# Attention scores from three stacked bf16 parts of queries and keys, in a four-layer transformer kernel on one core

### What does this kernel compute?

```python
x = x + _L1_xattn_ref(_layernorm(x), ctx_1024, ctx_1024, Wq, Wk, Wv, bq, bk, bv, Wo, bo)

def _L1_xattn_ref(query, key, value, Wq, Wk, Wv, bq, bk, bv, Wo, bo):
    q = query @ Wq.T + bq
    k = key @ Wk.T + bk
    v = value @ Wv.T + bv
    q = q.reshape(B, Tq, H, hd).transpose(0, 2, 1, 3)      # H = 16, hd = 8
    k = k.reshape(B, Tk, H, hd).transpose(0, 2, 1, 3)
    v = v.reshape(B, Tk, H, hd).transpose(0, 2, 1, 3)
    scores = jnp.einsum('bhqd,bhkd->bhqk', q, k) / jnp.sqrt(jnp.float32(hd))
    attn = jax.nn.softmax(scores, axis=-1)
    out = jnp.einsum('bhqk,bhkd->bhqd', attn, v)
    out = out.transpose(0, 2, 1, 3).reshape(B, Tq, E)
    return out @ Wo.T + bo
```

### Which lines change?

Queries and keys are split into three bf16 parts each (a value rounded to bf16, the rest rounded, the rest of that). GpSimd makes the parts of a group of four tiles in four operations of 128x512. SyncE stores them in DRAM (`c.thirds`) and loads them back by eight DMAs per group and side, so that the 32 rows of a row group hold four slots of eight features of one head. `SLOTS` names the part in each slot: with half 0 a matmul sums the four products of the two larger parts, with half 1 the four products with a smaller part. Scores for the maxima use half 0 only, turned scores both halves. Each job is now 4 (scores) or 8 (turned scores) bf16 matmuls of 32 rows by 128 columns in place of one in fp32, one for each head; a fill begins with the first half of the turned scores of both jobs, and the scores for the maxima go with the second half. The rings of three groups replace `qbd` and `kbd`. The copies on VectorE and GpSimd are gone. Each projection block makes the parts for three jobs of group and side; the attention block makes the rest. Weights of the value and output projections are permuted on the host to match the new order of heads, and two inputs of the masks are loaded into a buffer that is free at that time.

```diff
+class Thirds:
+
+
+    QUERY, KEY = 0, 1
+    RING, OPS = 3, 4
+    SLOTS = (((0, 0, 1, 1), (0, 2, 1, 2)), ((0, 1, 0, 1), (2, 0, 2, 1)))
+    EARLY = 3
+
+    def __init__(self, nc, c, layer, own):
+        self.layer = layer
+        self.jobs = [(self.KEY, 0), (self.KEY, 1), (self.QUERY, 0), (self.QUERY, 1)]
+        self.jobs += [(side, g) for g in range(2, NG) for side in (self.KEY, self.QUERY)]
+        self.made, *self.stored = semaphores(nc, c, f"t{layer}", "made st0 st1")
+        landed = semaphores(nc, c, f"t{layer}", "q0 q1 q2 k0 k1 k2")
+        self.landed = (landed[0:3], landed[3:6])
+        self.rings = tuple(scratch(nc, own, f"t{layer}", dict(
+            q=([P, self.RING, 2, 4, GN], BF16), k=([P, self.RING, 2, 4, GN], BF16))))
+        spare = c.gates.rearrange("p t e -> p (t e)")
+        self.pieces = spare[:, 0:3 * GN].bitcast(BF16).rearrange("p (b s n) -> p b s n", b=2, s=3)
+        self.rest = spare[:, 3 * GN:4 * GN]
+
+
+def thirds_first(nc, c, s, pool, n):
+
+    side, g = s.jobs[n]
+    whole = (c.qT, c.keys[s.layer])[side][:, g * GN:(g + 1) * GN]
+    if n >= 2:
+        pool.wait_ge(s.stored[n % 2], 16 * (n // 2))
+    nc.gpsimd.tensor_copy(s.pieces[:, n % 2, 0, :], whole).then_inc(s.made, 1)
+    pool.wait_ge(s.made, s.OPS * n + 1)
+    nc.gpsimd.tensor_tensor(s.rest, whole, s.pieces[:, n % 2, 0, :], ALU.subtract).then_inc(s.made, 1)
+
+
+def thirds_rest(nc, c, s, pool, n):
+
+    pool.wait_ge(s.made, s.OPS * n + 2)
+    nc.gpsimd.tensor_copy(s.pieces[:, n % 2, 1, :], s.rest).then_inc(s.made, 1)
+    pool.wait_ge(s.made, s.OPS * n + 3)
+    nc.gpsimd.tensor_tensor(s.pieces[:, n % 2, 2, :], s.rest, s.pieces[:, n % 2, 1, :],
+                            ALU.subtract).then_inc(s.made, 1)
+
+
+def thirds_sync(nc, c, s, sp, n, turned_jobs=None):
+
+    side, g = s.jobs[n]
+    table = c.thirds[side][:, :, g * GN:(g + 1) * GN]
+    sp.wait_ge(s.made, s.OPS * (n + 1))
+    sp.dma_start(table, s.pieces[:, n % 2]).then_inc(s.stored[n % 2], 16)
+    sp.wait_ge(s.stored[n % 2], 16 * (n // 2 + 1))
+    if g >= s.RING:
+        sp.wait_ge(turned_jobs, 4 * GT * (g - s.RING + 1))
+    spread = table.rearrange("(j m) s n -> m j s n", j=4)
+    for half in range(2):
+        for k in range(4):
+            sp.dma_start(s.rings[side][k::4, g % s.RING, half], spread[:, :, s.SLOTS[side][half][k], :]
+                         ).then_inc(s.landed[side][g % s.RING], 16)
 def project(nc, c, layer, own):
...
-    c.qbd, c.kbd = scratch(nc, own, f"h{layer}", dict(qbd=([P, 2, 4, GN], F32), kbd=([P, 2, 4, GN], F32)))
+    c.pieces = thirds = Thirds(nc, c, layer, own)
...
+        @block.sync
+        def _(sp):
+            for n in range(thirds.EARLY):
+                thirds_sync(nc, c, thirds, sp, n)
+
+        @block.gpsimd
+        def _(pool):
+            for n in range(thirds.EARLY):
+                if n == 2:
+                    pool.wait_ge(q_ready, 1)
+                thirds_first(nc, c, thirds, pool, n)
+                thirds_rest(nc, c, thirds, pool, n)
...
-            def expand(wide_of, of):
-                for j in range(4):
-                    nc.vector.tensor_scalar(wide_of[:, 0, j, :], of[:, cols(0)], c.head_of[:, j:j + 1], None, ALU.mult)
...
-            expand(c.kbd, c.keys[layer])
-            dve.wait_ge(q_ready, 1)
-            expand(c.qbd, c.qT)
 def attend(nc, c, layer, own):
...
+        @block.sync
+        def _(sp):
+            for n in range(thirds.EARLY, len(thirds.jobs)):
+                thirds_sync(nc, c, thirds, sp, n, st_psum)
+
         @block.tensor
         def _(pe):
 
-            def score_heads(t, n):
-                job, r = 4 * t + n, rows(SCORE_ROWS[n])
-                if n == 0 and t % GT == 0 and t >= GT:
-                    pe.wait_ge(keys_wide, t // GT)
-                if job >= 3:
+            def score_head(t, n, j):
+                job, r, g = 4 * t + n, rows(SCORE_ROWS[n]), t // GT
+                if n == 0 and j == 0 and t % GT == 0:
+                    for landed in thirds.landed:
+                        pe.wait_ge(landed[g % 3], 16 * 8 * (g // 3 + 1))
+                if j == 0 and job >= 3:
                     pe.wait_ge(maxed, job - 2)
-                return nc.tensor.matmul(score_bank[job % 3], c.qT[r, tokens(t)], c.kbd[r, t // GT % 2, :, within(t)],
-                                        start=True, stop=not masked)
-
-            def turned_heads(t, n):
-                job, r = 4 * t + n, rows(TURNED_ROWS[n])
-                if n == 0 and t % GT == 0 and t >= GT:
-                    pe.wait_ge(queries_wide, t // GT)
-                if job >= 3:
+                return nc.tensor.matmul(score_bank[job % 3][:, j * P:(j + 1) * P], queries[r, g % 3, 0, j, within(t)],
+                                        keys[r, g % 3, 0, j, within(t)], start=j == 0, stop=not masked and j == 3)
+
+            def turned_head(t, n, j, half):
+                job, r, g = 4 * t + n, rows(TURNED_ROWS[n]), t // GT
+                if j == 0 and half == 0 and job >= 3:
                     pe.wait_ge(exp_ready, job - 2)
-                nc.tensor.matmul(turned_bank[job % 3], c.keys[layer][r, tokens(t)], c.qbd[r, t // GT % 2, :, within(t)],
-                                 start=True, stop=False)
+                nc.tensor.matmul(turned_bank[job % 3][:, j * P:(j + 1) * P], keys[r, g % 3, half, j, within(t)],
+                                 queries[r, g % 3, half, j, within(t)], start=half == 0 and j == 0,
+                                 stop=False)
...
             def fill(s, st, half):
 
                 jobs = (2 * half, 2 * half + 1)
-                for n in jobs:
-                    if live(s):
-                        last = score_heads(s, n)
-                        if not masked:
-                            last.then_inc(scores, 1)
-                    if live(st):
-                        turned_heads(st, n)
+                if live(st):
+                    for j in range(4):
+                        for n in jobs:
+                            turned_head(st, n, j, 0)
+                for j in range(4):
+                    for n in jobs:
+                        if live(st):
+                            turned_head(st, n, j, 1)
+                        if live(s):
+                            last = score_head(s, n, j)
+                            if j == 3 and not masked:
+                                last.then_inc(scores, 1)
                 if masked:
...
-            def expand(g, k):
-
-                if not 1 <= g < NG:
-                    return
-                wide, of, freed, ready = ((c.kbd, c.keys[layer], scores, keys_wide), (c.qbd, c.qT, st_psum, queries_wide))[k // 2]
-                if k % 2 == 0 and g >= 2:
-                    pool.wait_ge(freed, 4 * GT * (g - 1))
-                for j in (2 * (k % 2), 2 * (k % 2) + 1):
-                    last = nc.gpsimd.tensor_scalar(wide[:, g % 2, j, :], of[:, g * GN:(g + 1) * GN],
-                                                   c.head_of[:, j:j + 1], 1.0, ALU.mult, ALU.mult)
-                if k % 2 == 1:
-                    last.then_inc(ready, 1)
-
+            thirds_first(nc, c, thirds, pool, thirds.EARLY)
+            thirds_rest(nc, c, thirds, pool, thirds.EARLY)
             for i in range(NT + 2):
                 parts(i - 1)
                 spread_values(i - 2)
-                expand(i // GT + 1, i % GT)
+                n = thirds.EARLY + 1 + i // 2
+                if n < len(thirds.jobs):
+                    (thirds_rest if i % 2 else thirds_first)(nc, c, thirds, pool, n)
```

More of the change, by code:

```diff
@@ L377, in attend @@
     causal, masked = layer == 0, layer in (0, 2)
-    (keys_wide, queries_wide, scores, maxed, hi_ready, parts_ready, mt_psum, mt_ready, st_psum, exp_ready, vx_ready,
+    (scores, maxed, hi_ready, parts_ready, mt_psum, mt_ready, st_psum, exp_ready, vx_ready,
      pv_psum, pv_ready, back_psum, rd_ready, n_ready, at_psum, at_ready, y_psum, bo_added, x_ready,
@@ L381, in attend @@
         nc, c, f"a{layer}",
-        "kx qx s max hi parts mtp mt st exp vx pvp pv back rd n atp at y bo x bn link")
+        "s max hi parts mtp mt st exp vx pvp pv back rd n atp at y bo x bn link")
     wo = c.wa[:, layer, 3, :]
@@ L392, in attend @@
     SCORE_ROWS, TURNED_ROWS = (0, 1, 2, 3), (2, 3, 0, 1)
+    thirds = c.pieces
+    queries, keys = thirds.rings
     def live(t):
@@ L1827, in convert_masks @@
 def convert_masks(nc, c):
-    nc.vector.tensor_copy(c.ident_rows[:], c.ident_rows_in[:])
+    nc.vector.tensor_copy(c.ident_rows[:], c.ident_rows_in)
     for side in range(2):
@@ L1840, in setup @@
         nc, c, "su", "first load clear stats link zero bvw bvp late")
-    c.ident_rows_in, c.umask = scratch(nc, c.ctx, "late", dict(identr=([P, 4, P], F32), umask=([P, 2, 4, P], U8)))
+    late = c.values[3].rearrange("p t f -> p (t f)")
+    c.ident_rows_in = late[:, 0:4 * P].rearrange("p (s f) -> p s f", s=4)
```

(15 more changed lines are left out.)

### What did one profiled run look like?

How to read it: one execution, slowest core, us unless ns; L and a number is a source line. 1 busy time by engine, 2 the same in 40 slices (tenths; PEclk the granted TensorE clock), 3 DMA queues, 4 the chain that set the end, 5 groups by cost and what they waited for, 6 DMA issues and landing times. The chain is left out here.

```text
span 1438.6 us, 36709 instructions
## 1 busy us (share of the span) xinstructions
PE 1194.4 (83%) x13655; PEld 798.7 (56%) x13663; DVE 872.6 (61%) x2226; ACT 662.0 (46%) x1633; POOL 475.8 (33%) x965
## 2 busy tenths in 40 slices
PE   7999997999899988799649999984799995486640
PEld 4566665566466656499625555543366655354430
DVE  4577766455678865633454555546678865893335
ACT  4265665222466664166432444442466666252210
POOL 0254520100155510534223343300155520167860
PEclk9699999999899998899868999997799995695555
DMA  6000001910000003123100000001000003403337
GB/s 196 1 3 3 3 3 34 279 52 1 1 2 3 3 9 126 46 84 95 56 17 1 3 3 2 3 5 56 0 2 3 3 2 101 168 38 55 52 40 292
DMA packets 70666, 66.43 MB, mean 46 GB/s; under 512 B 10656, under 2 KB 63968, under 8 KB 69728
## 3 DMA queue, kind: packets, MB, share of 16 engines
q1 hardware_dynamic: 62304, 54.67, 11.7%
q0 software_dynamic: 8192, 9.45, 3.5%
HBM read 39.65 MB, written 24.43 MB: 45 GB/s over the span
## 5 line engine op out<-in xcount | busy, mean ns | idle before, releaser
L531 DVE TENSOR_REDUCE a_m<-psum 128x4 f32<-128x512 f32 x512 | 329.7, 686 | 197.7 <-PE psum L434 87.0
L573 ACT ACTIVATE a_pt<-psum 128x512 f32<-128x512 f32 x512 | 294.2, 600 | 268.5 <-PE psum L462 268.5
L418 PE MATMUL psum<-h_kbd,v_sb 32*128 32x512 f32 x1024 | 317.4, 673 | 14.4 <-PEq L249 11.4
L427 PE MATMUL psum<-h_qbd,k_T 32*128 32x512 f32 x768 | 231.6, 658 | 0.0
L471 PE MATMUL psum<-a_pt,v_x 128*32 128x128 f32 x4096 | 139.2, 277 | 1.0 <-ACT a_at L601 1.0
L618 POOL CAST max_parts<-a_m 128x16 bf16<-128x16 f32 x128 | 25.3, 198 | 339.6 <-DVE a_m L531 339.6
L462 PEld LDWEIGHTS psum<-a_mt,minus_sb 32*128 32x128 bf16 x2048 | 86.4, 94 | 84.2 <-issue 69.5
L418 PEld LDWEIGHTS psum<-h_kbd,v_sb 32*128 32x128 f32 x1024 | 90.5, 192 | 64.9 <-issue 37.1
L471 PEld LDWEIGHTS psum<-a_pt,v_x 128*32 128x32 f32 x4096 | 104.6, 110 | 14.8 <-issue 1.8
L462 PE MATMUL psum<-a_mt,minus_sb 32*128 32x128 bf16 x2048 | 109.4, 216 | 0.0
L642 POOL TENSOR_SCALAR h_kbd<-k_T,head_of 128x512 f32<-128x512 f32 x84 | 57.3, 695 | 132.1 <-SPq L403 132.1
(11 more groups left out here) (282 smaller groups left out, 2459.8 us busy)
## 6 DMA issues: line engine op xcount, KB each, us to landing
sum_rows<-zero_row SPq DMA_DIRECT2D x1, 8448.0 KB, 37.3
end_sums<-sum_rows SPq DMA_DIRECT2D x16, 512.0 KB, 9.7
w_up<-in_f_up SPq DMA_DIRECT2D x1, 4096.0 KB, 18.1
slots_x<-zero_row SPq DMA_DIRECT2D x2, 1536.0 KB, 9.9
e_xb<-slots_x SPq DMA_DIRECT2D x48, 64.0 KB
slots_y<-e_y SPq DMA_DIRECT2D x48, 64.0 KB
w_w<-in_f_w SPq DMA_DIRECT2D x1, 2064.0 KB, 9.0
ctx_T<-in_ctxT SPq DMA_DIRECT2D x4, 512.0 KB, 6.0
```

Source lines behind the costliest of these rows:

```text
L418: return nc.tensor.matmul(score_bank[job % 3], c.qT[r, tokens(t)], c.kbd[r, t // GT % 2, :, within(t)], start=True, stop=not masked)
L427: nc.tensor.matmul(turned_bank[job % 3], c.keys[layer][r, tokens(t)], c.qbd[r, t // GT % 2, :, within(t)], start=True, stop=False)
L531: nc.vector.reduce_max(m[:, t % 2, 4 * r:4 * r + 4], score_bank[job % 3].rearrange("p (h k) -> p h k", h=4), AX).then_inc(maxed, 1)
L573: nc.scalar.activation(pt[:, t % 2, 4 * r:4 * r + 4, :].rearrange("p h q -> p (h q)"), turned_bank[job % 3], ACT.Exp, scale=scale).then_in ...
```

### How long did it take before?

| | |
|---|---|
| median of 3 runs | 1438.79 us (1437.41 to 1440.62) |
| profiled execution: its span | 1438.6 us |
| busy, whole span | TensorE 1194.4, VectorE 872.6, ScalarE 662.0, GpSimd 475.8 us |
| L531, maxima on VectorE | 512 of 686 ns |
| L573, exponentials on ScalarE | 512 of 600 ns |
| L418, L427, fp32 score matmuls (two records each) | 1024 records each, 673 and about 657 ns |
| L642, GpSimd's copies | 196 of 693 to 695 ns |
| attention of layer 2, from 800 to 880 us | 53 maxima in 80 us, 6.0 us a tile |
| attention of layer 3, from 1080 to 1160 us | 75 maxima in 80 us, 4.3 us a tile |

### What was predicted before the run?

TensorE was taken to bound all four attention stages. Gains of 64 x 0.57 + 32 x 0.7 + 32 x 0.8 = 84 us, less 4 us for starts, gave 1359 us, range 1325 to 1402.

### What happened to the run time?

Faster: a run takes 0.55% less time than it did.

The changed kernel takes 1429.75 us (median of 7 runs, 1428.03 to 1438.07) where the kernel before takes 1439.87 us in the same runs: a ratio of 0.9945, 95% interval 0.9925 to 0.9966. The forecast was 1359 us. The sign is right and the size is not: of the 80 us forecast 10 arrived by the two medians, 8 by the ratio.

A forecast was written before the change was run, and what follows sets the result against it.

The forecast's parts named there:

- The bound on TensorE before: All four attention stages before the change: TensorE bounds them, busy for the whole of the stretch in layer 1.
- The price of a fill: TensorE, turned and plain scores: 0.56 us instead of 0.96, so 0.80 us less for a tile with two fills.
- VectorE level with TensorE: Layers 1 and 3: VectorE 3.51 and TensorE 3.52 us a tile, coupled by three banks; 3.75 us taken, gain 0.57.
- Layer 0: Layer 0's attention: from 4.57 to about 3.9 us a tile, a gain of 0.7 us.
- The starts, the second wrong term: Starts, where the first parts go through DRAM: 4 us kept back in all.
- The step that failed: Parts' way through DRAM: 4 us kept back for starts, no term for it in the steady state.
- The sum: Attentions: 64 x 0.57 + 32 x 0.7 + 32 x 0.8 = 84 us gained, with 4 us kept back.
- GpSimd: GpSimd swaps two multiplications for one conversion and one subtraction, about 2.0 against 1.4 us; fits at 3.0 us a tile.
- The way to slower that I named: Layers 0, 1, 3: conversion and subtraction over 2 us each, GpSimd sets 5 us a tile, about 1470 us; slower 0.10.

The follow-up runs named there:

- the kernel with three stores, the store ahead and earlier parts: Changed kernel with three stores and four loads a job, stores ahead of loads, GpSimd one job earlier, queries of group 0 first: 1392.49 us, ratio 0.9662.

### Why the forecast had the sign right and the size wrong

**The main cause.** Most of the saving was lost again because SyncE, and not an engine that computes, set the pace of layers 1 and 3. It moves the parts in one chain: one store, its landing, then eight loads, and only then the next store. In the trace of layer 1 such a job takes 9.6 us (3.2 to 4.6 us from the store's issue to the first load, 5.5 to 6.0 us for the eight loads), and two jobs feed a group of four tiles, so a group takes 19.3 us. The engines need 13.6 us for it. With the transfers of the later groups left out, and the waits for them, the kernel took 1363.6 us and not 1429.75, and groups in layer 1 took 13.6 us and not 18.6 to 20.1. So the transfers cost 66 us. With every transfer kept and only the next store issued before the loads it took 1385.2 us, 45 of the 66 us back by SyncE's order alone; with the parts made one job earlier as well 1375.5. Some 60 us of the loss lie in layers 1 and 3. The 8.5 us of layer 0 are not this chain: TensorE waits for no load within that stage, and its attention takes 142.5 us with the store ahead and the parts made earlier, as long as in the changed kernel (141.9) and longer than the 133.4 us without the transfers. Why is open.

**The bound on TensorE before.** I said that TensorE sets the pace of all four attentions. That held: in the kernel before it has at most 1.5 us of idle time in any of them. And layer 2, where the engines need 20.1 us a group and the chain 19.3, fell from 24.2 to 20.1 us a group, and it had the same 20.1 us with the later transfers left out.

**The price of a fill.** From the pace of the mask and maxima matmuls in the trace before I took 0.56 us for the new score matmuls of a fill, 0.40 us less than the fp32 ones. Measured are 1.00 us from the start of a fill to the transpose behind it, for 1.52 before: 0.52 us less, or 1.0 us a tile. Layer 2 gained (24.2 - 20.1) / 4 = 1.0 us a tile where I had 0.8.

**VectorE level with TensorE.** I forecast 3.75 us a tile for layers 1 and 3, with something lost between two level engines. Without the later transfers it is 3.40 us, with VectorE 39.17 of 40 us busy and TensorE 39.69: next to nothing is lost, and the two need 3.33 and 3.37 us a tile where I had put them at 3.51 and 3.52. This was too cautious by 0.35 us a tile. Layer 0, at 16.3 to 17.3 us a group, is at 4.1 to 4.3 us where I had 3.9. But its start was misread too: 35 maxima in 40 us gave me 4.57 us a tile before, and its groups took 19.1 us, 4.8 us a tile.

**The starts, the second wrong term.** I kept 4 us back for four starts. In the changed kernel what lies outside the attentions grew by 21.8 us: the first maximum of layer 1 came 10.6 us after the end of the last matmul of the projection, and 2.2 us after it before the change, because three jobs of 8.1 to 8.4 us ran one after another (the queries of group 0 as the third). With half the loads left out it came 2.1 us after it, and the first maximum of layer 0 at 46.9 us, as before the change (47.0). So this is the same chain and not a cost of its own. With the later transfers left out the gain of the attentions is 24.9 + 24.3 + 32.2 + 20.9 = 102 us and the loss outside them 26 us, together the 76 us by which its span is shorter. The forecast had 84 us for the one and 4 for the other, so it was close to that run's 1363.6 us by luck, with two errors that nearly cancel; as a forecast of the changed kernel it failed at a step that wasn't in it at all.

**The step that failed.** The sum counted the way of the parts through DRAM as a start cost of 4 us in all and put it at nothing in the steady state, without a reason; beside it stood only GpSimd's operations. Measured, SyncE's chain took 19.3 us a group in layers 1 and 3 where I had 15.0 (3.75 us a tile), and the starts cost 21.8 us. I had 16 jobs of nine DMAs for each layer in the diff, and a wait for the store in each, and didn't add them up. I read no row of the trace before for what a DMA costs its issuing queue, and even one landing a job was left out of the steady state.

**GpSimd.** I put it at 3.0 us a tile, fitting. It fits, at 2.2 us a tile without the later transfers (25.79 of 40 us busy): its conversions take 616 ns and its subtractions 1.16 us, and leaving them out of the later groups as well moved the total by 2 us, within the noise. The way to slower that I named, GpSimd setting 5 us a tile, didn't happen; layers 1 and 3 did get slower, by 8.3 and 6.8 us, by another way.

**The clock.** It wasn't in the forecast. In layer 1 it was at its lower level for 52.7 us of 144.4, and with the later transfers left out for 19.0 of 111.8. The lower level comes with the stops of TensorE for the landings: at 439.85 us in layer 1 it had stood still for 4.29 us, and then the attention-times-values matmuls of a fill took 1.94 us and not 1.08. Of the 60 us that the later transfers cost in layers 1 and 3, 37.5 us are such waits within the stages; the other 23 us go with 62 us more at the lower level. That is a difference of two traces, and no run held the clock alone.

**Bytes, not the limit.** Half the bytes in as many loads gave 1425.6 us, half as many loads (with half the bytes too) 1342.8, and the kernel with the store ahead and earlier parts moved 195 to 199 GB/s in layer 1 where the changed one moved 150.

### What carries over to other kernels?

When a change sends data through DRAM inside a loop, write down the issuing queue as an engine of its own: issues times their duration, plus every landing that the queue waits for, per iteration, next to the time that the compute engines need. Issue the store of the next job before the loads of this one, so that its landing is covered; here one reordering was worth 45 us of 1430. Even then count the issues by their mean: a job of nine took 7.1 us where nine times 0.65 us are 5.9, and two such jobs are still longer than the 13.6 us that the engines need. And look at the outermost dimension of a DMA before fewer, larger ones are called better.

### What did the runs show of the hardware?

A load of 64, 128 or 256 KB cost SyncE's queue about 0.6 us: median 605 ns with 64 KB and with 128 KB, 600 ns with 256 KB. Single ones took up to 2.0 us, so the mean of the 128 KB loads was 669 ns, and 711 ns (up to 2.1 us) in the kernel with the store ahead and earlier parts. What lengthens single ones wasn't tried.

Three stores whose outermost dimension is 4 kept the DMA engines at 0.20 to 0.33 of their time and 70 to 111 GB/s, and the next load started 6.5 us after the last of them; behind four stores with 32 rows outermost, of the same bytes, it started after 2.8 us (medians). The Trainium skill's page "DMA: Bandwidth & Descriptors", section "Why a DMA increments its semaphore by 16 and not by 1", says that a DMA is spread over the largest number of engines, up to 16, that divides the slowest dimension of both its access patterns, so 4 here; the share of about a quarter agrees with that.

The same page of the Trainium skill says, in its section "Issuing engines are not separate DMA queues", that DMAs issued by several engines run on the same 16 DMA engines, and that starting them from several at once saves only issue time. No run here issued the loads from a second engine, so whether that would have freed this chain wasn't tried.

A normalization on VectorE (128x128, fp32, in SBUF) took 342 ns in the mean in layer 1 of the kernel before, and 501 ns beside GpSimd's conversions and subtractions, the longest of them 1322 ns. In the kernel with three stores, the store ahead and earlier parts its mean was 509 ns, and with part of GpSimd's work moved behind it 424 ns.
